# Macaron block on one Trainium2 chip: matmul order in both feed-forward stages, the first scores and one masked key copy rearranged

## Chip, cores and metric

The kernel runs on the 8 cores of one Trainium2 chip, the same program on each, one batch element (256 tokens of 128 features) per core. The cores don't exchange anything. The time is the device time of the slowest core in microseconds (us).

## The reference, cut to what matters

```python
x = x + 0.5 * ffn(layernorm(x))         # up 128->512, gelu, down 512->128
x = x + attn(layernorm(x))              # 16 heads of 8, causal, softmax, shared WO
x = x + 0.5 * ffn(layernorm(x))         # the same weights as the first
# ffn(x): h = gelu(butterfly(x @ W_exp + b_exp, up) + up_bias)
#         y = butterfly(h, down) @ W_con + b_con + down_bias
```

The butterflies (nine stages of 2x2 mixes over 512 features) are linear, so the kernel folds them on the chip into one up weight `WUP` (128x512) and one down weight `WDN` (512x128) before the first FFN uses them. Layer norm has no affine part. Everything is float32 in and out.

## The kernel before, in words

A core holds its 256 tokens as two halves of 128 (`U` = 2, called u = 0 and u = 1). All engines run instruction lists written out by hand, each in its own order, tied by semaphores; the order of the lists is what sets the schedule.

**Fold of the weights** (to about 14 us): tables, products and TensorE multiplications make `WUP` and `WDN`. `fold_down` (line 929) makes the two halves of `WDN`; VectorE (line 711) and ScalarE (line 498) copy one half each out of PSUM.

**First FFN.** `up(0, u, k)` (line 910) is one 128x128x128 float32 matmul, `gelu(0, u, k)` (line 492, ScalarE) takes its result to `HT`, `down(0, u, k)` (line 919) adds one of four chunks into the output bank of half u. A float32 matmul shows as two PE rows. TensorE's order is: four ups of half 0, the fold of `WDN`, two ups of half 1, the four downs of half 0, the other two ups of half 1, the four downs of half 1. The downs take chunks 0, 1, 2, 3, while the gelus come in the order 0, 2, 1, 3.

**Second layer norm.** VectorE runs, in this order: residual of half 0 (line 721), its statistics (lines 608 and 614), the same for half 1, then the normalisations of half 0 and half 1 (line 618). GpSimd makes 1/sqrt of the variance (`rstd_half`, line 369). TensorE fills its wait with `warm(5)` (line 854: multiplications of ones, 512 columns, whose result nobody reads), transposes half 0 (line 865), and runs `warm(1)`. ScalarE copies the transposed half to `XNT` (line 444).

**Keys, queries, values.** Index 0 and 1 are the two halves of tokens for the first stack of eight heads, 2 is the second stack of heads over all tokens. TensorE: `keys(0)`, `queries(0)`, transpose of half 1, `keys_second(0)`, `values(0)`, `warm(2)`, `keys(1)`, `queries(1)`, `keys_second(1)`, `values(1)`, `scores(0)`, `queries(2)`, `scores(1)`. `high_k` and `high_q` (lines 507 and 512, ScalarE) write a rounded copy, `low_k` and `low_q` (lines 734 and 741, VectorE) the rest that the rounding left. K is then copied once per head with the other heads' rows zeroed: `MASKS` deals these copies to VectorE (line 750), ScalarE (line 520) and GpSimd (line 420), the last four heads go by DMA from SyncE. An engine counts its copies up in order, and `scores(i)` waits for the highest count that its heads need (`masks_for`).

```python
MASKS = {"vector": [(0, (0,)), (1, (0,)), (0, (1,)), (1, (1,))],
         "scalar": [(2, (0,)), (3, (0,)), (2, (1,)), (3, (1,))],
         "gpsimd": [(h, (half,)) for half in range(2) for h in (4, 5, 6, 7)] + [(h, BOTH) for h in (8, 9, 10, 11)]}
```

**Attention.** Thirteen steps of up to four heads: `scores(i)` (lines 1000 and 1003), the negated row maxima (line 762, VectorE), exponentials (line 540, ScalarE), transposes of the probabilities (line 1024), copies to SBUF (lines 770 and 548), product with V (line 1042). Step 0 is heads 0 to 3 of query half 0; step 6 is the first that needs heads 8 to 11, and so all of GpSimd's copies. Just after the maxima of step 0, VectorE adds the bias to V (line 804) and runs `low_k(2)`.

**Second FFN.** After the output projection (line 1082), the third layer norm goes half by half, half 0 on ScalarE (line 582), half 1 on VectorE (line 618). TensorE: transpose of half 0, `warm(2)`, four ups of half 0 (line 910), two downs (line 919), the transpose of half 1 (line 865), two downs, a wait for half 1 in `XNT`, four ups, four downs. ScalarE: four gelus of half 0, the copy of the transposed half 1 to `XNT` (line 444), four gelus of half 1. VectorE: the residuals (line 721), after which SyncE writes each half out (line 332).

Of the kernel before, what the change touches and what calls it, by code (L numbers as in the profile page):

```python
# [13 lines left out]
S, D, H = 256, 128, 16  # L14
DH = D // H
HID = 4 * D
C = HID // D
LOW = D.bit_length() - 1
U = S // 128
# [10 lines left out]
for n, (u, g) in enumerate(UNITS):  # L30
# [1 line left out]
    STEPS += [(n, range(a, b)) for a, b in zip(cuts, cuts[1:])]  # L32

BOTH = (0, 1)
MASKS = {"vector": [(0, (0,)), (1, (0,)), (0, (1,)), (1, (1,))],
         "scalar": [(2, (0,)), (3, (0,)), (2, (1,)), (3, (1,))],
         "gpsimd": [(h, (half,)) for half in range(2) for h in (4, 5, 6, 7)] + [(h, BOTH) for h in (8, 9, 10, 11)]}
BY_DMA = range(12, 16)
DMAS = 2 * len(BY_DMA)

# [16 lines left out]
FOLD_AFTER = 5  # L57
OT_ON_VECTOR = LAST - 2
WARMUP = 11
WARM_LN = (5, 1, 2)  # L60
WARM_END = (1, 2)
DIAGONALS = [(half, c, a) for half in range(2) for c in range(2) for a in range(2)]
CHUNKS = [2 * a + c for c in range(2) for a in range(2)]
# [57 lines left out]
def build(nc, x, tables, w_exp, w_con, w_qk, w_v, w_o, cols, rows, out):  # L121
    ctx = ExitStack()
    with ctx:
# [3 lines left out]
        def sem(name):  # L127
            return ctx.enter_context(nc.semaphore(name))


        X = [sb(f"X{n}", [128, U, D]) for n in range(3)]
# [4 lines left out]
        XNT = sb("XNT", [128, S])  # L136
# [77 lines left out]
        vs_zero = sem("vs_zero")  # L214
# [6 lines left out]
        xn_act = sem("xn_act")  # L221
        xnt_done = sem("xnt_done")
        xnt_ready = sem("xnt_ready")
        inside_ready = sem("inside_ready")
        e_up_ready = sem("e_up_ready")
        e_both_ready = sem("e_both_ready")
# [24 lines left out]
        down_done = sem("down_done")  # L251
        x_ready = sem("x_ready")
# [181 lines left out]
        def _(act):  # L434
# [7 lines left out]
            def copy_xnt(n, u, sign=1.0):  # L442
                act.wait_ge(xnt_done, U * n + u + 1)
                act.activation(XNT[:, u * 128:(u + 1) * 128], XNT_BANK[n][u][:, 0:128], ACT.Copy, scale=sign).then_inc(xnt_ready, 1)
# [138 lines left out]
            copy_xnt(2, 0, -1.0)  # L583
            for k in range(C):
                gelu(1, 0, k)
            copy_xnt(2, 1)
            for k in range(C):
                gelu(1, 1, k)

# [1 line left out]
        def _(dve):  # L591
# [6 lines left out]
            def stats(n, halves):  # L598

                for u in halves:  # L600
                    moments(n, u)
                for u in halves:
                    aggregate(n, u)
# [12 lines left out]
            def normalise(n, u):  # L616
                dve.wait_ge(rs_ready, U * n + u + 1)
                dve.tensor_scalar(XN[:, u, :], X[n][:, u, :], MV[:, u, 0:1], RS[:, u:u + 1],
                                  ALU.subtract, ALU.mult).then_inc(xn_ready, 1)
# [97 lines left out]
            def residual(n, u, ps, done, dst, ready):  # L717

                dve.wait_ge(xb_ready, U * n + u + 1)
                dve.wait_ge(*done)  # L720
                dve.tensor_tensor(dst[:, u, :], XB[n][:, u, :], ps[:, 0:D], ALU.add).then_inc(ready, 1)

            for u in range(U):
                residual(0, u, FFN_DOWN[0][u], (down_done, u + 1), X[1], x_ready)
                stats(1, [u])
            for u in range(U):
                normalise(1, u)

            def low_k(n):

                a, at = KQ_OF[n]
                low = slice(HALF_ROWS, D)
                dve.wait_ge(k_high, n + 1)
                dve.scalar_tensor_tensor(KS[low, a, at], K_AT[n][low, :], COL[low, COL_BK + a:COL_BK + a + 1],  # L734
                                         KS[low, a, at].bitcast(F32), ALU.add, ALU.subtract).then_inc(k_low, 1)

            def low_q(n):

                a, at = KQ_OF[n]
                dve.wait_ge(q_high, n + 1)  # L740
                dve.scalar_tensor_tensor(QP[:, a, 1, at], Q_AT[n], BQS[:, a:a + 1], QP[:, a, 0, at].bitcast(F32),
                                         ALU.add, ALU.subtract).then_inc(q_low, 1)

            def masked_k(wanted):

                at = slice(wanted[0] * 128, (wanted[-1] + 1) * 128)
                dve.wait_ge(k_low, wanted[-1] + 1)
                for h, halves in MASKS["vector"]:
                    if halves == wanted:
                        dve.tensor_scalar(KM[:, h, at], KS[:, h // HPS, at], HM[:, h % HPS:h % HPS + 1], None, ALU.mult).then_inc(km_dve, 1)  # L750

            dve.wait_ge(biases_ready, 1)
            for n in range(U):
                low_k(n)
                low_q(n)
                masked_k((n,))

            def maxima(i):

# [39 lines left out]
            for i in range(len(STEPS) + 1):  # L799
                if i < len(STEPS) - 1:  # L800
                    maxima(i)
                if i == 0:
                    dve.wait_ge(qkv_done, V_DONE)
                    dve.tensor_tensor(VS[:, :, :, 0:DH], V_AT.rearrange("p (u h d) -> p u h d", u=U, d=DH),
                                      ROW[:, ROW_BV, :].rearrange("p (h d) -> p h d", d=DH).unsqueeze(1).to_broadcast([128, U, H, DH]),
                                      ALU.add).then_inc(v_ready, 1)
                    low_k(2)
                n = unit_ends(i - FOLD_AFTER)
                if n == 4:

                    copy_p(i - 2)
                    zh(n)
                elif n is not None:
                    zh(n, lambda: copy_p(i - 2))
                elif i == len(STEPS):
                    copy_ot(OT_ON_VECTOR)
                    copy_p(i - 2)
                elif i >= 2:
                    copy_p(i - 2)
                if i == 2:  # L820
                    low_q(2)
                if i == len(STEPS) - 2:
                    maxima(i + 1)
# [19 lines left out]
            moments(2, 1)  # L843
            aggregate(2, 1)
            normalise(2, 1)
            residual(2, 0, FFN_DOWN[1][0], (down_done, U + 1), Y, y_ready)
            residual(2, 1, FFN_DOWN[1][1], (down_done, U + 2), Y, y_ready)

        @block.tensor
        def _(pe):  # L850
# [53 lines left out]
            def up(n, u, k):  # L904

                c = CHUNKS[k]
                if u and (n == 0 or k >= C // 2):

                    pe.wait_ge(gelu_done, C * U * n + k + 1)
                pe.matmul(FFN_UP[n][k][:, 0:128], WUP[:, c * 128:(c + 1) * 128], XNT[:, u * 128:(u + 1) * 128],  # L910
                          start=True, stop=True).then_inc(up_done, 1)

            def down(n, u, k):

                c = CHUNKS[k] if n else k
                pe.wait_ge(gelu_done, C * (U * n + u) + CHUNKS.index(c) + 1)
                if n == 0 and u == 0 and c % 2 == 0:
                    pe.wait_ge(wdn_act if c else wdn_dve, 1)
                ins = pe.matmul(FFN_DOWN[n][u][:, 0:D], HT[:, c, u * 128:(u + 1) * 128], WDN[:, c, :],  # L919
                                start=k == 0, stop=k == C - 1)  # L920
                if k == C - 1:
                    ins.then_inc(down_done, 1)
# [14 lines left out]
                up(0, 0, k)  # L937
            for nb in range(2):
                fold_down(nb)
            for k in range(C // 2):  # L940
                up(0, 1, k)
            for k in range(C):
                down(0, 0, k)
            for k in range(C // 2, C):
                up(0, 1, k)
            for k in range(C):
                down(0, 1, k)

            def keys(n):
                a, at = KQ_OF[n]  # L950
# [2 lines left out]
            def queries(n):  # L953
                a, at = KQ_OF[n]
                return pe.matmul(Q_AT[n], WQS[:, a, :], XNT[:, at], start=True, stop=True)

            def keys_second(u):
                at = slice(u * 128, (u + 1) * 128)
                return pe.matmul(K_AT[2][:, at], WQK[:, 2 * STACKS - 1, :], XNT[:, at], start=True, stop=True)

            def values(u):
                return pe.matmul(V_AT[:, u * D:(u + 1) * D], XNT[:, u * 128:(u + 1) * 128], WV[:, :], start=True, stop=True)
# [14 lines left out]
            pe.wait_ge(xnt_ready, U + 2)  # L977
            keys(1).then_inc(qkv_done, 1)
            queries(1).then_inc(qkv_done, 1)
            keys_second(1).then_inc(qkv_done, 1)  # L980
            values(1).then_inc(qkv_done, 1)

            def scores(i):

# [100 lines left out]
            for i in range(len(STEPS)):  # L1085
                scores(i)
                if i == 0:
                    queries(2).then_inc(qkv_done, 1)
                if i >= 2:
                    transposed_p(i - 2)  # L1090
                if unit_ends(i - FOLD_AFTER) is not None:
                    transposed_o(unit_ends(i - FOLD_AFTER))
                if unit_ends(i - PV_AFTER) is not None:
                    pv(unit_ends(i - PV_AFTER))
# [21 lines left out]
            pe.wait_ge(xnt_ready, 2 * U + 1)  # L1116
            for k in range(C):
                up(1, 0, k)
            for k in range(C // 2):
                down(1, 0, k)  # L1120
            transposed_x(2, 1)
            for k in range(C // 2, C):
                down(1, 0, k)
            pe.wait_ge(xnt_ready, 2 * U + 2)
            for k in range(C):
                up(1, 1, k)
            for k in range(C):
                down(1, 1, k)

# [78 lines left out]
```

## Time and profile before

| what | value |
|---|---|
| median of 3 runs (range) | 55.63 us (55.56 to 55.83) |
| the profiled execution's own time | 55.7 us |
| its span, slowest core (core 1) | 54.1 us (cores 53.3 to 54.1) |
| busy: PE / VectorE / ScalarE / GpSimd | 89% / 62% / 69% / 46% |
| granted TensorE clock, all cores | 0.995 to 1.000 |

The span runs from the first to the last instruction of a core; the profiled execution's own time holds 1.6 us more than that. Rows of the trace give a start and a duration, both in us from the span's start. Matmuls are pipelined, so a PE row's duration is longer than what it takes from the next one: a group's duration less that of one row, divided by the count less one, is the pace.

### The profile page before, as it was taken

What the parts mean: (1) busy time and instruction counts of PE and PEld (TensorE: products, weight loads), DVE (VectorE), ACT (ScalarE), POOL (GpSimd) and SP (SyncE); (2) the same over time, 40 slices, a digit from 0 to 9 for tenths busy, and PEclk for the clock granted to TensorE, in tenths of its full rate; (3) what the DMA queues carried; (4) which work ended last, traced back from release to release, by engine and by line L of the source; (5) the groups of instructions that cost most, each with busy time, mean ns of one, the idle gap of its engine ahead of it and who ended that gap; (6) DMA issues with size and microseconds to landing.
All of it is one profiled execution on the core that took longest, in us unless ns stands there. A gap on an engine that the chain in (4) does not pass through costs nothing.

```text
span 54.1 us, 1452 instructions; the slowest of 8 cores (53.3 to 54.1 us)
## 1 busy us (share of the span) xinstructions
PE 48.4 (89%) x351; PEld 34.5 (64%) x351; DVE 33.5 (62%) x108; ACT 37.2 (69%) x109; POOL 25.1 (46%) x56
## 2 busy tenths in 40 slices
PE   1999997998998959987999999999999999799920
PEld 1333886897897237952666768767785665498910
DVE  0519936939804634799987963994999676522020
ACT  0828569898459626779989769888777877273800
POOL 3797199099795140999999740000000007150000
PEclk9999999999999999999999999999999999999999
DMA  0399977000000000000000000000000000000101
GB/s 0 79 243 177 277 179 211 2 0 6 0 12 12 0 0 0 0 0 0 6 12 12 12 6 12 0 0 0 0 0 12 6 0 0 0 0 6 48 0 48
DMA packets 1720, 1.87 MB, mean 34 GB/s; under 512 B 368, under 2 KB 1200, under 8 KB 1712
## 3 DMA queue, kind: packets, MB, share of 16 engines
q1 hardware_dynamic: 1568, 1.76, 13.3%
q8 instruction: 3, 0.05, 0.4%
q10 hardware_dynamic: 144, 0.02, 0.2%
q14 instruction: 5, 0.04, 0.2%
HBM read 1.58 MB, written 0.13 MB: 32 GB/s over the span
## 4 chain that ended last, share of the span: by engine, by line
PE 69%; DVE 9%; ACT 8%; issue 7%; POOL 1%; DVEq 0%; ACTq 0%; POOLq 0%
PE P L1024 11%; PE P L854 10%; PE P L1003 8%; PE P L919 8%; PE P L1042 7%; PE P L910 5%; PE P L1000 4%; PE P L898 3%; PE P L872 3%; PE P L929 3%; PE P L880 2%; ACT PX L540 2%; PE P L1071 2%; DVE DN L672 2%; ACT KS L507 1%
## 5 line engine op out<-in xcount | busy, mean ns | idle before, releaser
L540 ACT ACTIVATE PX<-P,NM 128x128 f32<-128x128 f32 (+1 forms) x32 | 11.3, 421 | 1.6 <-DVE NM L762 1.2
L762 DVE TENSOR_REDUCE NM<-P 128x2 f32<-128x512 f32 (+2 forms) x13 | 8.3, 646 | 2.8 <-PE P L1003 2.6
L369 POOL TENSOR_TENSOR RS<-MV,HALF 128x1 f32<-128x1 f32 x4 | 2.2, 558 | 16.2 <-DVE MV L614 16.2
L420 POOL TENSOR_SCALAR KM<-KS,HM 128x128 fp32r<-128x128 f32 (+1 forms) x12 | 8.4, 718 | 2.1 <-DVE KS L734 2.1
L1003 PE MATMUL P<-KM,QP 128*128 128x512 f32 (+1 forms) x26 | 9.1, 434 | 0.0
L854 PE MATMUL P<-const-bfloat16-1.0 128*128 128x512 bf16 x22 | 8.1, 505 | 1.1 <-PEq L1168 1.1
L1024 PE MATMUL P<-IDF,PX 128*128 128x128 f32 x48 | 7.5, 275 | 0.4 <-ACT PX L540 0.4
L1024 PEld LDWEIGHTS P<-IDF,PX 128*128 128x128 f32 x48 | 5.6, 140 | 2.6 <-issue 1.7
L492 ACT ACTIVATE HT<-P,BUP 128x128 f32<-128x128 f32 x16 | 4.7, 366 | 2.1 <-PE P L910 2.1
L770 DVE COPY PT<-P 128x512 f32<-128x512 f32 (+1 forms) x9 | 5.6, 617 | 0.0
L854 PEld LDWEIGHTS P<-const-bfloat16-1.0 128*128 128x128 bf16 x22 | 2.6, 124 | 3.9 <-issue 3.5
L919 PE MATMUL P<-WDN,HT 128*128 128x128 f32 x32 | 4.9, 287 | 0.2 <-ACT HT L492 0.2
L910 PE MATMUL P<-XNT,WUP 128*128 128x128 f32 x32 | 4.5, 280 | 0.1
L919 PEld LDWEIGHTS P<-WDN,HT 128*128 128x128 f32 x32 | 4.2, 190 | 0.5 <-issue 0.3
L910 PEld LDWEIGHTS P<-XNT,WUP 128*128 128x128 f32 x32 | 4.0, 191 | 0.8 <-issue 0.8
L1003 PEld LDWEIGHTS P<-KM,QP 128*128 128x128 f32 x26 | 4.3, 193 | 0.1
L1042 PE MATMUL P<-PT,VS 128*32 128x128 f32 x88 | 4.3, 281 | 0.0
L1000 PE MATMUL P<-MSK,IDB 128*128 128x256 bf16 (+2 forms) x13 | 3.9, 303 | 0.1
L449 ACT ACTIVATE DIAG<-IDF,COL 128x128 f32<-128x128 f32 x8 | 2.5, 390 | 1.2 <-DMA COL<-cols 1.2
L548 ACT ACTIVATE PT<-P 128x512 f32<-128x512 f32 x4 | 2.4, 597 | 1.1 <-PE P L1024 1.0
L399 POOL TENSOR_SCALAR PARTD<-DN,COL 128x128 f32<-128x128 f32 x4 | 2.4, 616 | 1.3 <-DVE DN L672 1.3
L1042 PEld LDWEIGHTS P<-PT,VS 128*32 128x32 f32 x88 | 2.1, 108 | 1.3 <-issue 1.3
(115 smaller groups left out, 88.4 us busy)
## 6 DMA issues: line engine op xcount, KB each, us to landing
WEXP<-w_exp SPq DMA_DIRECT2D x1, 258.0 KB, 3.9
WCON<-w_con SPq DMA_DIRECT2D x1, 256.0 KB, 5.0
WQK<-w_qk SPq DMA_DIRECT2D x1, 256.0 KB, 5.7
ROW<-rows SPq DMA_DIRECT2D x1, 256.0 KB, 5.7
TAB<-tables SPq DMA_DIRECT2D x1, 176.0 KB, 2.9
X<-x SPq DMA_DIRECT2D x1, 128.0 KB, 4.1
WO<-w_o SPq DMA_DIRECT2D x1, 128.0 KB, 5.6
KM<-KS SPq DMA_DIRECT2D x8, 8.0 KB
```

Of the source, the lines that this page charges most:

```text
L420: pool.tensor_scalar(KM[:, h, at], KS[:, h // HPS, at], HM[:, h % HPS:h % HPS + 1], None, ALU.mult).then_inc(km_pool, 1)
L492: act.activation(HT[:, c, u * 128:(u + 1) * 128], FFN_UP[n][k][:, 0:128], ACT.Gelu, bias=BUP[:, c:c + 1])\
L540: ins = act.activation(PX[:, i % 2, n * keys:(n + 1) * keys], S_BANK[i % 3][:, n * keys:(n + 1) * keys], ACT.Exp, bias=NM[:, i % 3, n:n + ...
L762: dve.tensor_reduce(NM[:, i % 3, 0:n], S_BANK[i % 3][:, 0:width(i)].rearrange("p (n k) -> p n k", n=n), AX.X, ALU.max, negate=True).then_i ...
L770: dve.tensor_copy(PT[:, i % PT_BUFS, 0:width(i) // 128, :], PT_BANK[i % 2][:, 0:width(i)].rearrange("p (n q) -> p n q", q=128)).then_inc(p ...
L854: pe.matmul(bank[:, :], ONES[:, 0:128], ONES, start=True, stop=True)
L910: pe.matmul(FFN_UP[n][k][:, 0:128], WUP[:, c * 128:(c + 1) * 128], XNT[:, u * 128:(u + 1) * 128], start=True, stop=True).then_inc(up_done, 1)
L919: ins = pe.matmul(FFN_DOWN[n][u][:, 0:D], HT[:, c, u * 128:(u + 1) * 128], WDN[:, c, :], start=k == 0, stop=k == C - 1)
L1000: pe.matmul(by_tile[:, 1::2, :] if u else by_tile, IDB[:, :], MSK[:, 0:len(heads), :], start=True, stop=False, skip_group_check=True)
L1003: ins = pe.matmul(ps[:, 0:width(i)], QP[:, a, part, u * 128:(u + 1) * 128], KM[:, HPG * g + heads.start:HPG * g + heads.stop, 0:(u + 1) * ...
L1024: ins = pe.transpose(PT_BANK[i % 2][:, n * 128:(n + 1) * 128], PX[:, i % 2, n * 128:(n + 1) * 128], IDF[:, :])
L1042: ins = pe.matmul(OT_BANK[n % 3][quadrant(r), 0:128], VS[:, keys, HPG * g + r, :], PT[:, i % PT_BUFS, (r - heads.start) * (u + 1) + keys, ...
```

## The change

It has three places. In the first FFN all four ups of half 1 stand ahead of the downs of half 0, and the filler before the second layer norm's transpose is 8 multiplications long where it was 5. In the attention's start `keys_second(1)` and `values(1)` stand behind `scores(0)`, and the masked key copy of head 1, half 0, is the first of GpSimd's list where it was the second of VectorE's. In the second FFN the transpose of half 1 stands behind the first down where it was behind the second, its copy to `XNT` is VectorE's where it was ScalarE's, and three of half 1's ups stand ahead of the last down of half 0. The rewritten loops of VectorE give the same order as before, and the new wait for `vs_zero` is for a memset of the kernel's start.

```diff
-MASKS = {"vector": [(0, (0,)), (1, (0,)), (0, (1,)), (1, (1,))],
+MASKS = {"vector": [(0, (0,)), (0, (1,)), (1, (1,))],
-         "gpsimd": [(h, (half,)) for half in range(2) for h in (4, 5, 6, 7)] + [(h, BOTH) for h in (8, 9, 10, 11)]}
+         "gpsimd": [(1, (0,))] + [(h, (half,)) for half in range(2) for h in (4, 5, 6, 7)] + [(h, BOTH) for h in (8, 9, 10, 11)]}
-WARM_LN = (5, 1, 2)
+WARM_LN = (8, 1, 2)
@@ ScalarE
             for k in range(C):
                 gelu(1, 0, k)
-            copy_xnt(2, 1)
@@ VectorE
                     dve.wait_ge(qkv_done, V_DONE)
+                    dve.wait_ge(vs_zero, 1)
@@
             normalise(2, 1)
+            dve.wait_ge(xnt_done, U * 2 + 2)
+            dve.tensor_copy(XNT[:, 128:S], XNT_BANK[2][1][:, 0:128]).then_inc(xnt_dve, 1)
             residual(2, 0, FFN_DOWN[1][0], (down_done, U + 1), Y, y_ready)
@@ TensorE
-            for k in range(C // 2):
+            for k in range(C):
                 up(0, 1, k)
-            for k in range(C):
-                down(0, 0, k)
-            for k in range(C // 2, C):
-                up(0, 1, k)
-            for k in range(C):
-                down(0, 1, k)
+            for u in range(U):
+                for k in range(C):
+                    down(0, u, k)
@@
             queries(1).then_inc(qkv_done, 1)
-            keys_second(1).then_inc(qkv_done, 1)
-            values(1).then_inc(qkv_done, 1)
@@
                 scores(i)
                 if i == 0:
+                    keys_second(1).then_inc(qkv_done, 1)
+                    values(1).then_inc(qkv_done, 1)
                     queries(2).then_inc(qkv_done, 1)
@@
-            for k in range(C // 2):
-                down(1, 0, k)
+            down(1, 0, 0)
             transposed_x(2, 1)
-            for k in range(C // 2, C):
-                down(1, 0, k)
-            pe.wait_ge(xnt_ready, 2 * U + 2)
-            for k in range(C):
-                up(1, 1, k)
+            down(1, 0, 1)
+            down(1, 0, 2)
+            pe.wait_ge(xnt_dve, 1)
+            up(1, 1, 0)
+            up(1, 1, 1)
+            up(1, 1, 2)
+            down(1, 0, 3)
+            up(1, 1, 3)
             for k in range(C):
                 down(1, 1, k)
```

## Rows read from the trace of the kernel before

**Rows 1.** The page's first line and the granted clock in 40 slices.

```profile
span 54.1 us, 1452 instructions; the slowest of 8 cores (53.3 to 54.1 us)
...
PEclk9999999999999999999999999999999999999999
```

**Rows 2.** The chain that ended last: start, duration, engine, tile, line.

```profile
18.75 0.35 DVE XN L618
...
23.62 0.70 DVE NM L762
...
25.68 0.63 PE P L1024 x4
```

**Rows 3.** Timeline from 14 us, TensorE and ScalarE in the first FFN.

```profile
14.50 0.61 PE L910 MATMUL P<-XNT,WUP 128*128 128x128 f32 x4
...
14.95 1.06 PE L919 MATMUL P<-WDN,HT 128*128 128x128 f32 x8
15.04 0.62 ACT L492 ACTIVATE HT<-P,BUP 128x128 f32<-128x128 f32 x2
...
16.84 0.91 PE L919 MATMUL P<-WDN,HT 128*128 128x128 f32 x6 [0.16 <-ACT HT L492]
...
17.58 1.25 PE L854 MATMUL P<-const-bfloat16-1.0 128*128 128x512 bf16 x5
```

**Rows 4.** The same timeline, second layer norm up to its first transpose.

```profile
16.90 0.20 DVE L614 BATCH_NORM_AGGREGATE MV<-ST 128x2 f32<-128x9 f32 x1
...
17.25 0.57 POOL L369 TENSOR_TENSOR RS<-MV,HALF 128x1 f32<-128x1 f32 x1 [0.55 <-DVE MV L614]
...
17.85 0.29 DVE L721 TENSOR_TENSOR X<-XB,P 128x128 f32<-128x128 f32 x1 [0.75 <-PE P L919]
...
18.64 0.20 DVE L614 BATCH_NORM_AGGREGATE MV<-ST 128x2 f32<-128x9 f32 x1
...
19.23 0.30 PE L865 MATMUL P<-IDF,XN 128*128 128x128 f32 x1 [0.40 <-DVE XN L618]
```

**Rows 5.** The same timeline, from the masked keys to the first scores.

```profile
21.53 0.69 ACT L520 ACTIVATE KM<-KS,HM 128x128 fp32r<-128x128 f32 x2
...
22.57 0.81 PE L1003 MATMUL P<-KM,QP 128*128 128x512 f32 x2
...
23.63 0.45 ACT L507 ACTIVATE KS<-P,COL 128x256 fp32r<-128x256 f32 x1
```

**Rows 6.** The masked copies by line: ns min/median/max, first and last start.

```profile
L750 DVE TENSOR_SCALAR KM<-KS,HM x4: 280/299/323, 21.7 to 23.4; 128x128 fp32r<-128x128 f32 x4
...
L420 POOL TENSOR_SCALAR KM<-KS,HM x12: 597/606/919, 21.6 to 29.1; 128x128 fp32r<-128x128 f32 x8, 128x256 fp32r<-128x256 f32 x4
```

**Rows 7.** Timeline of TensorE, the scores of step 6.

```profile
30.85 0.39 PE L1000 MATMUL P<-MSK,IDB 128*128 128x512 bf16 x1
```

**Rows 8.** Timeline from 43 us, second FFN from half 1's normalisation.

```profile
47.79 0.40 DVE L618 TENSOR_SCALAR XN<-X,MV,RS 128x128 f32<-128x128 f32 x1 [0.80 <-POOL RS L369]
48.16 0.72 PE L919 MATMUL P<-WDN,HT 128*128 128x128 f32 x4
...
48.71 0.27 PE L865 MATMUL P<-IDF,XN 128*128 128x128 f32 x1
...
49.08 0.28 ACT L444 ACTIVATE XNT<-P 128x128 f32<-128x128 f32 x1 [0.22 <-PE P L865]
...
49.50 1.13 PE L910 MATMUL P<-XNT,WUP 128*128 128x128 f32 x8
...
49.94 2.68 SPq L332 DMA_DIRECT2D out<-Y  x2
50.05 1.14 ACT L492 ACTIVATE HT<-P,BUP 128x128 f32<-128x128 f32 x4 [0.70 <-PE P L910]
...
50.57 1.23 PE L919 MATMUL P<-WDN,HT 128*128 128x128 f32 x8
```

**Rows 9.** VectorE's groups by form: the other 128x128 copy out of PSUM.

```profile
L826 DVE COPY ZT<-P 128x128 f32<-128x128 f32 x1 | 0.3, 292 | 0.4 <-PE P L1075 0.4
```

More of the change, by code:

```diff
@@ L223, in build @@
         xnt_ready = sem("xnt_ready")
+        xnt_dve = sem("xnt_dve")
         inside_ready = sem("inside_ready")
@@ L721, in residual @@
                 dve.tensor_tensor(dst[:, u, :], XB[n][:, u, :], ps[:, 0:D], ALU.add).then_inc(ready, 1)
-            for u in range(U):
-                residual(0, u, FFN_DOWN[0][u], (down_done, u + 1), X[1], x_ready)
-                stats(1, [u])
+            residual(0, 0, FFN_DOWN[0][0], (down_done, 1), X[1], x_ready)
+            stats(1, [0])
+            residual(0, 1, FFN_DOWN[0][1], (down_done, 2), X[1], x_ready)
+            stats(1, [1])
             for u in range(U):
@@ L752, in _ @@
             dve.wait_ge(biases_ready, 1)
[L753 to L756, printed above, removed]
+            low_k(0)
+            low_q(0)
+            masked_k((0,))
+            low_k(1)
+            low_q(1)
+            masked_k((1,))
             def maxima(i):
```

## The prediction

> **What bounds the kernel now.** I read the page first: the slowest core's span is 54.1 us, and TensorE has its full clock, the higher of its two levels (2.4 GHz), in every slice [rows 1]. The profiled execution took 55.7 us, 0.07 above the median of the runs (55.63), so 1.6 us lie around the span. I take a saving in the span as a saving in the median.
>
> Then the chain of waits [rows 2]. From the first transposes of probabilities at 25.68 to the output projection it stays on TensorE, so that stretch moves as a block with whatever releases its start. Ahead of it and behind it the chain hops from engine to engine, and there the order of the lists counts. So I read the timeline at the three places of the change. In the first FFN, TensorE stands still from about 16.7 to 16.84 for a gelu whose up was issued only after the downs of half 0 [rows 3]. In the layer norm behind it, half 0 is ready early but is normalised only at 18.75, as VectorE takes half 1's residual and statistics first [rows 2, 4]: the end of the downs of half 1 sets the time. At the first scores the maxima start at 23.62, in VectorE's own order [rows 2]. In the second FFN, TensorE waits for the transposed half 1 until 49.50 [rows 8].
>
> **First FFN: 0.35 us.** The pace of an ungated float32 pass is (1.06 - 0.275)/7 = 0.112 us [rows 3]; 0.275 us is the last row's own length (16.84 to 17.75 is 0.91 for six, the first taking 0.07 more as the engine had stood still). In the new order the 8 passes of the ups of half 1 run from 14.50 to 15.39, those of the downs of half 0 to 16.28, those of half 1 to 17.18, the last result at 17.34. Do the gelus keep up? ScalarE starts the first two at 15.04 and about 15.3, so the other two, whose ups are now done by 15.4, go at about 15.57 and 15.83 and end by 16.2. The downs of half 1 need them from 16.28 on. The stall is gone: 17.75 becomes 17.34, and half 1's residual could start at 17.43 where it started at 17.85 [rows 4].
>
> The price is half 0: its downs end at 16.44 where they ended at 16.01, 0.43 later. Its residual starts at 16.54. From a residual's start to that of the aggregate is 18.64 - 17.85 = 0.79, so the aggregate starts at 17.33, and the next instruction of VectorE can start 0.11 behind it, as half 0's normalisation did behind the aggregate at 18.64 [rows 2, 4]. So half 1's residual starts at 17.44 (ready 17.43), its aggregate at 18.23, and the normalisation of half 0 at 18.34. GpSimd's 1/sqrt started 0.35 after the aggregate and took 0.57 [rows 4]: from 17.33 it is done at 18.25, and the normalisation follows 0.1 later, at 18.35. Both paths meet: 18.35 for 18.75, a gain of 0.40. One step in this rests on a single row: the aggregate at 18.64 lasts 0.20, and the next instruction started at 18.75, ahead of its end [rows 2, 4]. Were each such hand-over to cost the full 0.20, both would be 0.09 later, and the gain 0.22; that is rival B below. The Trainium skill (VectorE: DVE Perf Modes, The DRAIN you can't avoid) says that the next op doesn't start until the pipe is empty after every op; by that the 0.22 would stand, and the trace here disagrees for this pair.
>
> The filler: 8 multiplications at (1.25 - 0.39)/4 = 0.215 take 1.72 us from 17.18, to 18.90 [rows 3]; 0.39 is the length of another row of 512 bfloat16 columns [rows 7]. The transpose's input is there 0.48 after the normalisation's start (18.75 to 19.23) [rows 2, 4], at 18.83, so the longer filler costs 0.07 of the gain, and the transpose itself, no longer after a standstill, ends 0.03 sooner (0.27 for 0.30). Transpose end: 19.53 becomes 19.17. **Gain 0.35**, bounds 0.22 and 0.42. Everything behind it up to the second scores hangs on this transpose and moves along.
>
> **First scores: nothing.** In old times: `scores(0)` starts at about 22.55, right behind `values(1)`, and its last two multiplications run from 22.57 to 23.38 [rows 5]. Without these four passes (0.45 us) TensorE is free at about 22.1, and the masks decide: ScalarE's second ends at 22.22 [rows 5], GpSimd's new one starts at 21.61 and takes 0.60 [rows 6], so about 22.35 with the hand-over of 0.14 seen from XN to the transpose. The scores come 0.2 sooner. But the maxima don't start for the scores: VectorE has its two masks of half 1 ahead, the last starting at 23.4 [rows 6], and the maxima follow at 23.62. The scores' end at 23.38 with 0.1 for the hand-over, 23.48, has slack already. VectorE's dropped mask (0.30) lay in a gap, as its next instruction waits for ScalarE. **Cost or gain 0**, bounds 0 and -0.2. Moved work: `keys_second(1)` and `values(1)` run from 23.0 to 23.45, and the first is read by ScalarE at 23.63 [rows 5], late by nothing; V is added only after the maxima. `queries(2)` ends at 23.9, and `scores(1)` waits for the same masks as before, until about 23.85; at most 0.05 lost, with VectorE busy beyond it.
>
> GpSimd's list is 0.60 longer. Its last copy ended at 29.1 + 0.92 = 30.0 [rows 6]; now 30.6, and with 0.14 TensorE can take it at 30.77. `scores(6)`, which needs it, starts at 30.85 [rows 7]. Cover 0.08; if it is gone, every further 0.1 us of GpSimd is 0.1 us of the block. I cost it at 0, bounds 0 and +0.1.
>
> **Second FFN: 0.17 us.** Half 1 is normalised by 48.19, so its transpose can start at 48.33 [rows 8]. Behind the first down it starts at 48.45 (that down runs from 48.16, its first pass 0.18, its second 0.11), where it started at 48.71: 0.26 sooner. The copy to SBUF on VectorE takes 0.29 [rows 9] against 0.28 on ScalarE [rows 8], so `XNT` is ready 0.25 sooner and the first up goes at 49.25 for 49.50. Two downs fill to about 49.05. The first gelu starts 0.55 after the first up's start, and four take 1.14 where two take 0.62 [rows 3, 8]: 0.26 apart, 0.36 long. The first three come 0.25 sooner, at 49.80, 50.06, 50.32. The fourth up stands behind the last down of half 0: 49.25 + 0.07 + 8 x 0.112 = 50.2, so its second pass ends near 50.6 and its gelu starts at 50.68, 0.15 sooner than 50.05 + 3 x 0.26 = 50.83. The last down waits for that gelu's end (51.04) plus 0.15, starts at 51.2, and ends 0.15 + 0.275 later, at 51.63, for 51.80 [rows 8]. **Gain 0.17**, bounds 0.10 and 0.25. The first half's output is complete 0.9 us later, its DMA goes at about 50.8 for 49.94 and its issue is over long before the second's at about 52.1: nothing lost. VectorE's copy delays nobody, for it waits next for downs.
>
> **Sum.** 0.35 + 0 + 0 + 0.17 = 0.52 us: 55.7 becomes 55.18, and the median 55.63 becomes 55.11. By the bounds: from 0.22 + 0.10 - 0.10 = 0.22 to 0.42 + 0.2 + 0.25 = 0.87.
>
> **Rivals.**
> *A. One of the two gains is eaten.* The second FFN's end is held by four gelus in a row and four downs; if the last up is later than I have it, or the filler and GpSimd hold the layer norm, 0.17 or 0.35 alone is left: 55.28 to 55.46. For it: three bounds meet within 0.1 us at the transpose. Against: each is built from rows of the same instructions. Chance 0.17.
> *B. Hand-overs of VectorE cost their full length.* Then 0.22 + 0.17 = 0.39, 55.24. For it: the residual reads PSUM and I have only one row for an aggregate's follower. Chance 0.08.
> *C. The first scores pay after all.* If the maxima did wait for the scores, 0.2 more: 54.9. Against: 23.48 is ahead of 23.62, and the masks of half 1 stand between. Chance 0.08.
> *D. Slower: GpSimd's masks stretch.* One of them now stands before `scores(0)`, and all thirteen before `scores(6)`. They run beside VectorE's masks. If they took each other's place in SBUF, each of 13 copies longer by d delays `scores(6)` by 13d - 0.08; from d = 0.05 the gain of 0.52 is gone, and at d = 0.08 the kernel stands at 56.1. Against: the eight short copies took 0.597 to 0.61 us with VectorE's masks beside some and not others, and VectorE's took 0.28 to 0.32 [rows 6]. The Trainium skill (SBUF — State Buffer, Who interferes with whom) has a VectorE `tensor_scalar` in a two-port mode and a GpSimd instruction lock each other out for a full instruction; the rows show no such block here. Chance 0.05.
>
> **How the numbers follow.** My own case has 0.62, with 54.95 to 55.3 as its range. The range of 54.85 to 55.45 takes in B, most of A and C, and leaves out D and the worst of A. Half a per cent, 0.28 us, is about what a measurement of this kernel can tell from no change. Faster by more than that: my case, B, C and half of A less some scatter, 0.80. Within it: the rest of A, 0.15. Slower: 0.05.
>
> **What would show it.** In the profile after: no idle of TensorE for a gelu between the ups and the filler, the last down of the first FFN ending near 17.3 (relative to the fold's end at 14.50), the normalisation of half 0 0.35 to 0.4 sooner, the transpose right behind the filler. The maxima of step 0 as far behind the transpose as before, though the scores start 0.2 sooner relative to it. GpSimd's thirteenth copy ending just ahead of `scores(6)`. The transpose of half 1 in the second FFN starting 1.36 us after the first up (1.62 before), and the last down ending 4.5 us after it (4.7 before). I am wrong if GpSimd is what releases `scores(6)`, if the maxima follow the scores, or if the fourth gelu is later than the up order allows.

## The result, and the profile after

The changed kernel takes 55.41 us in the median of 22 runs, beside 55.81 for the kernel before on the same chips; the ratio is 0.9927, with a 95% interval of 0.9908 to 0.9946: 0.41 us less (0.30 to 0.51). The forecast was 0.52 us, or 0.9907.

The page and the chain after; columns as in [rows 2]:

```profile
span 53.6 us, 1458 instructions; the slowest of 8 cores (52.9 to 53.6 us)
...
PEclk9999999999999999999999999999999999999999
```

```profile
14.61 0.89 PE P L916 x8
15.50 1.79 PE P L925 x16
...
23.04 0.28 DVE KM L751
23.32 0.61 DVE NM L765
...
25.30 0.63 PE P L1025 x4
...
48.89 0.91 PE P L916 x6
49.80 0.22 PE P L925 x2
50.02 0.22 PE P L916 x2
50.24 1.08 PE P L925 x8
```

Ups and downs of the first FFN now follow each other without a gelu between them. The maxima of step 0 (line 765) still follow VectorE's mask (line 751), not the scores. At the end TensorE's own work fills the chain from 48.89.

The timeline after, of the first FFN and layer norm; the counterparts are [rows 3, 4]:

```profile
14.44 1.06 PE L916 MATMUL P<-XNT,WUP 128*128 128x128 f32 x8
...
14.98 1.19 ACT L493 ACTIVATE HT<-P,BUP 128x128 f32<-128x128 f32 x4
...
15.34 1.95 PE L925 MATMUL P<-WDN,HT 128*128 128x128 f32 x16
...
17.29 0.20 DVE L614 BATCH_NORM_AGGREGATE MV<-ST 128x2 f32<-128x9 f32 x1
17.34 1.69 PE L860 MATMUL P<-const-bfloat16-1.0 128*128 128x512 bf16 x7
17.45 0.29 DVE L721 TENSOR_TENSOR X<-XB,P 128x128 f32<-128x128 f32 x1
...
18.36 0.34 DVE L618 TENSOR_SCALAR XN<-X,MV,RS 128x128 f32<-128x128 f32 x1
...
18.87 0.28 PE L871 MATMUL P<-IDF,XN 128*128 128x128 f32 x1
```

(One of the filler's eight rows is missing from the record.) Counted from the first up of half 1 (14.50 before, 14.44 after), the downs end at 2.85 for 3.25, the normalisation starts at 3.92 for 4.25, the transpose at 4.43 for 4.73. Second FFN, the counterparts of [rows 8]:

```profile
48.08 0.27 PE L871 MATMUL P<-IDF,XN 128*128 128x128 f32 x1
...
48.45 0.29 DVE L851 COPY XNT<-P 128x128 f32<-128x128 f32 x1 [0.64 <-PE P L871]
...
48.89 0.91 PE L916 MATMUL P<-XNT,WUP 128*128 128x128 f32 x6
49.45 1.26 ACT L493 ACTIVATE HT<-P,BUP 128x128 f32<-128x128 f32 x4 [0.95 <-PE P L916]
...
50.08 1.23 PE L925 MATMUL P<-WDN,HT 128*128 128x128 f32 x8
```

Since starts differ by up to 1.2 us from core to core, I compare three stretches, each the median of the eight cores of a profile: **A** from the first up of half 1 in the first FFN to the first transposes of probabilities, **B** from there to the residual behind the output projection, **C** from the second FFN's first up to the end of its last down. Within a kernel cores agree within 0.04 us, except cores with a longer mask, which are named below, and one core with a lower clock, at the end. Between B and C lie 3.21 us in every kernel. The labels below the second row are the experiments of the next section.

| kernel | A | B | C | ratio to before (95%) |
|---|---|---|---|---|
| before | 11.19 | 18.20 | 4.71 | |
| changed | 10.86 | 18.20 | 4.60 | 0.9927 (0.9908 to 0.9946) |
| ffn1_alone | 10.86 | 18.19 | 4.71 | 0.9961 (0.9934 to 0.9988) |
| ffn1_fill5 | 10.86 | 18.20 | 4.71 | 0.9973 (0.9949 to 0.9998) |
| scores_alone | 11.25 | 18.19 | 4.71 | 1.0006 (0.9980 to 1.0032) |
| ffn2_alone | 11.19 | 18.19 | 4.60 | 0.9975 (0.9951 to 0.9999) |
| after_gp14 | 10.70 | 19.87 | 4.60 | 1.0187 (1.0149 to 1.0225) |
| after_spare | 10.97 | 18.43 | 4.60 | 1.0015 (0.9988 to 1.0043) |
| after_up3 | 10.86 | 18.20 | 4.49 | 0.9885 (0.9850 to 0.9920) |
| after_tfirst | 10.86 | 18.20 | 4.51 | 0.9896 (0.9858 to 0.9933) |
| after_all | 10.86 | 18.19 | 4.39 | 0.9870 (0.9833 to 0.9906) |
| after_all_again | 10.86 | 18.20 | 4.40 | 0.9879 (0.9838 to 0.9920) |
| all_act5 | 10.72 | 18.48 | 4.36 | 0.9951 (0.9915 to 0.9986) |
| all_act5_pad | 10.72 | 18.19 | 4.39 | 0.9885 (0.9842 to 0.9928) |

The change saves 0.33 in A, nothing in B and 0.11 in C: 0.44, within the interval of 0.30 to 0.51.

### The profile page after: what moved, and what is told of

Same layout as the page of the kernel before. It is cut to its first block, busy times and chain, and to the rows that moved or that the text cites. A ratio compares the mean times of both kernels' runs of the same rounds, so it can differ in the third digit from the quotient of the medians.

```text
span 53.6 us, 1458 instructions; the slowest of 8 cores (52.9 to 53.6 us)
## 1 busy us (share of the span) xinstructions
PE 47.8 (89%) x351; PEld 34.6 (64%) x354; DVE 33.5 (62%) x108; ACT 37.0 (69%) x108; POOL 25.6 (48%) x57
## 4 chain that ended last, share of the span: by engine, by line
PE 70%; ACT 9%; DVE 8%; issue 6%; POOL 1%; DVEq 0%; ACTq 0%; POOLq 0%
PE P L860 13%; PE P L1025 11%; PE P L1004 9%; PE P L925 7%; PE P L1043 7%; PE P L916 6%; PE P L1001 3%; PE P L904 3%; PE P L935 3%; ACT PX L541 2%; PE P L1072 2%; PE P L878 2%; DVE DN L672 1%; ACT KS L508 1%; DVE NM L765 1%
## 5 line engine op out<-in xcount | busy, mean ns | idle before, releaser
L421 POOL TENSOR_SCALAR KM<-KS,HM 128x128 fp32r<-128x128 f32 (+1 forms) x13 | 9.0, 718 | 2.1 <-DVE KS L735 2.1
```

Of the source, the lines that this page charges most:

```text
L421: pool.tensor_scalar(KM[:, h, at], KS[:, h // HPS, at], HM[:, h % HPS:h % HPS + 1], None, ALU.mult).then_inc(km_pool, 1)
```

## The experiments

**The parts, each alone.** The first FFN's part, added to the kernel before, with the filler of 8 and of 5:

```diff
-WARM_LN = (5, 1, 2)
+WARM_LN = (8, 1, 2)     # ffn1_alone; unchanged in ffn1_fill5
-            for k in range(C // 2):
+            for k in range(C):
                 up(0, 1, k)
-            for k in range(C):
-                down(0, 0, k)
-            for k in range(C // 2, C):
-                up(0, 1, k)
-            for k in range(C):
-                down(0, 1, k)
+            for u in range(U):
+                for k in range(C):
+                    down(0, u, k)
```

> Only the first FFN's part: all four ups of half 1 ahead of the downs of half 0, filler of 8. Landmark: from the first up of half 1 to the first transposes of probabilities, 11.18 us in the kernel before (14.50 to 25.68), 10.86 in the changed one (14.44 to 25.30). Theory (this part makes the whole of that 0.32, the first scores nothing): 10.86, and the time 0.3 us below the kernel before. Rival (the moved keys and values or the moved mask carry part of it): 10.9 to 11.1. The second FFN, from its first up to the end of its last down, stays at 4.71.

> The same order of ups and downs, but the filler stays at 5 multiplications. Theory: the filler of 8 holds the transpose of half 0, which with 5 starts 0.48 after the normalisation, 0.04 to 0.07 sooner; the landmark (up of half 1 to the probabilities' transposes) is 10.80. Rival (the filler keeps TensorE's clock up): the granted clock of some slices between 17 and 25 us falls to half and the landmark grows by 0.2 or more.

A is 10.86 with this part alone: all of the 0.33 is its own. With a filler of 5 the transpose starts 4.40 after the first up for 4.43, but the maxima 4.39 behind it for 4.37, and A is the same 10.86, not the expected 10.80. The transpose lasts 0.30 after a standstill and 0.27 right behind the filler, so it gets back the 0.03 that it starts later. So the filler costs nothing, which I had not expected, and leaving it short costs no clock either (0.999 to 1.000 on every core): neither the price nor the need that I gave it showed.

The attention's part and the second FFN's part, each added to the kernel before. The attention's edit (the second FFN's is the last part of the change, as it stands there):

```diff
-MASKS = {"vector": [(0, (0,)), (1, (0,)), (0, (1,)), (1, (1,))],
+MASKS = {"vector": [(0, (0,)), (0, (1,)), (1, (1,))],
-         "gpsimd": [(h, (half,)) for half in range(2) for h in (4, 5, 6, 7)] + [(h, BOTH) for h in (8, 9, 10, 11)]}
+         "gpsimd": [(1, (0,))] + [(h, (half,)) for half in range(2) for h in (4, 5, 6, 7)] + [(h, BOTH) for h in (8, 9, 10, 11)]}
-            keys_second(1).then_inc(qkv_done, 1)
-            values(1).then_inc(qkv_done, 1)
...
+                    keys_second(1).then_inc(qkv_done, 1)
+                    values(1).then_inc(qkv_done, 1)
                     queries(2).then_inc(qkv_done, 1)
```

> Only the attention's start: keys_second(1) and values(1) behind scores(0), head 1's mask of half 0 on GpSimd. Theory: scores(0) starts 0.15 to 0.2 sooner after the transpose of half 0, the maxima of step 0 start 0.39 after VectorE's first mask of half 1 as before, and the landmark stays at 11.18 within 0.03; the time is the same as before. GpSimd's last copy ends 0.60 later and scores(6) isn't moved. Rival 1 (the scores do release the maxima): landmark 11.0. Rival 2 (GpSimd's longer list holds scores(6)): from the probabilities' transposes to the residual behind the output projection more than 18.20 us.

> Only the second FFN's part: transpose of half 1 behind one down, its copy on VectorE, three ups ahead of the last down of half 0. Theory: from its first up to the end of its last down 4.60 us as in the changed kernel (4.71 before), the rest as before, so 0.1 us below the kernel before in time, which the timing can hardly tell. Rival (part of the gain there came from what the other parts left): 4.65 or more.

The first scores start 0.07 sooner behind VectorE's first `low_k`, and the maxima not at all: they start 2.55 behind it on four cores, as in the kernel before on all eight. On the other four they start at 2.66, and A is 11.30 there, 0.11 above the kernel before; I had expected it within 0.03. VectorE's masks on one core of each kind (line 750; ns min/median/max, first and last start), core 0 and core 2 of this run:

```profile
L750 DVE TENSOR_SCALAR KM<-KS,HM x3: 278/283/318, 21.5 to 23.2; 128x128 fp32r<-128x128 f32 x3
```

```profile
L750 DVE TENSOR_SCALAR KM<-KS,HM x3: 276/317/394, 21.5 to 23.2; 128x128 fp32r<-128x128 f32 x3
```

and GpSimd's thirteen beside them, on the same two cores:

```profile
21.36 9.01 POOL L420 TENSOR_SCALAR KM<-KS,HM 128x128 fp32r<-128x128 f32 x13 [2.08 <-DVE KS L734]
```

```profile
21.36 8.89 POOL L420 TENSOR_SCALAR KM<-KS,HM 128x128 fp32r<-128x128 f32 x13 [2.08 <-DVE KS L734]
```

Where VectorE's last mask takes 0.39 for 0.28, GpSimd's list is 0.12 shorter: one of the two waits for the other, and which one differs from core to core. On GpSimd it is the fourth copy, the one that runs beside VectorE's last mask, that takes 0.74 or 0.62. The kernel before has it too; its fourth copy on core 1, where the other seven short ones take 0.60 to 0.61:

```profile
L420 POOL TENSOR_SCALAR KM<-KS,HM x1: 744/744/744, 23.4 to 23.4; 128x128 fp32r<-128x128 f32 x1
```

The Trainium skill (SBUF — State Buffer, Who interferes with whom) says that a VectorE instruction in a two-port mode and a GpSimd instruction exclude each other, and that the one that issues first keeps the other blocked for its whole length. The trace agrees that one of them waits; here it costs the waiting one 0.11 to 0.12 us, less than the 0.28 or 0.60 that the other takes. The longer mask is on 1 of 32 cores in the four kernels without GpSimd's first mask (before, ffn1_alone, ffn1_fill5, ffn2_alone) and on 13 of 56 in those with it and with two VectorE masks for half 1, 10 of these in two kernels (scores_alone and after_spare); whether the moved mask makes it more frequent stays open. C is 4.60 with the second FFN's part alone.

**How thin is GpSimd's cover?** Two edits to the changed kernel:

```diff
# after_gp14
-MASKS = {"vector": [(0, (0,)), (0, (1,)), (1, (1,))],
+MASKS = {"vector": [(0, (0,)), (0, (1,))],
-         "gpsimd": [(1, (0,))] + [(h, (half,)) for half in range(2) for h in (4, 5, 6, 7)] + [(h, BOTH) for h in (8, 9, 10, 11)]}
+         "gpsimd": [(1, (0,)), (1, (1,))] + [(h, (half,)) for half in range(2) for h in (4, 5, 6, 7)] + [(h, BOTH) for h in (8, 9, 10, 11)]}
# after_spare: between GpSimd's ninth and tenth mask, a result nobody reads
+                    pool.tensor_scalar(SPARE[:, :], KS[:, 0, 0:128], HM[:, 0:1], None, ALU.mult)
```

> The changed kernel with one more masked copy (head 1, half 1) taken from VectorE and put second in GpSimd's list, 14 copies. It asks how thin the cover of scores(6) is. Theory (cover 0.1 us, the scores of step 6 wait for GpSimd's last copy): GpSimd's last copy ends 0.60 later, scores(6) starts 0.45 to 0.5 later relative to the probabilities' first transposes, and all behind it too: 18.20 us from those transposes to the residual behind the output projection becomes 18.6 to 18.7. The maxima of step 0 may start up to 0.2 sooner, as VectorE has one mask fewer, so the time is 0.2 to 0.5 above the changed kernel's. Rival (TensorE makes up for a wait there): 18.2 to 18.3.

> The changed kernel with one useless GpSimd copy of the same kind (0.60 us, into a spare tile) between its ninth and tenth masked copies, so that only the last four, which scores(6) needs, come later; it repeats the question of the run with 14 copies without that run's flaw, in which GpSimd stood still for keys of half 1. Theory (scores(6) has about 0.1 us of cover left in the changed kernel, and a wait behind it is paid in full): from the probabilities' first transposes to the residual behind the output projection 18.20 us becomes 18.65 to 18.75, and the time is 0.5 above the changed kernel's. Rival (the cover is thicker or the block makes up for it): 18.2 to 18.4.

The first missed, by a flaw of its own: the second mask needs keys of half 1, and GpSimd stood still for them. The rest of its list moved by 1.5 us, and B by 1.67 where I had expected 0.4 to 0.5:

```profile
21.41 0.61 POOL L421 TENSOR_SCALAR KM<-KS,HM 128x128 fp32r<-128x128 f32 x1 [2.09 <-DVE KS L735]
22.91 8.84 POOL L421 TENSOR_SCALAR KM<-KS,HM 128x128 fp32r<-128x128 f32 x13 [0.89 <-DVE KS L735]
```

The second has no such gap, and there the profile names GpSimd at the scores of step 6 (line 1004 in this kernel):

```profile
27.20 3.62 POOL L422 TENSOR_SCALAR KM<-KS,HM 128x256 fp32r<-128x256 f32 x4
```

```profile
30.96 0.38 PE L1004 MATMUL P<-MSK,IDB 128*128 128x512 bf16 x1 [0.17 <-POOL KM L422]
```

GpSimd's last copy ends 5.27 behind the first transposes of probabilities on six cores (those with the longer mask) and B is 18.43; on the other two it ends 5.49 behind them and B is 18.64. Both say that B grows once this end passes 5.04, and the 0.22 between the two ends shows as 0.21 in B. In the changed kernel it is 4.91, in the kernel before 4.33: the cover went from 0.71 to 0.13, and what goes past it is paid in full. The expected 18.65 to 18.75 was too high, as the cover is 0.13 for 0.1 and the longer mask on six cores shortens GpSimd's list. With the useless 0.6 us the time is that of the kernel before (1.0015, 0.9988 to 1.0043); the longer mask's 0.11 in A has a part in that.

after_gp14 shows two things more. With one VectorE mask fewer ahead of them, the maxima start 4.21 behind the transpose for 4.37: VectorE's masks hold them in the changed kernel. The scores end 4.05 behind the transpose in both, now only 0.16 ahead of the maxima, which is probably why less than a whole mask (0.28) is won. And GpSimd's last copy, at 6.42, is 1.38 past 5.04, while B grew by 1.67. The other 0.29 sits at the copy of the transposed Z of half 0 on VectorE (line 830), which starts 0.41 after its wait is over (core 2):

```profile
43.34 0.02 DVEq L829
43.36 0.41 issue
43.77 0.07 DVE ZT L830
```

**What bounds the second FFN now?** On the changed kernel, the last up one place forward, the transpose of half 1 one place forward, and both together with a filler of 7 for 8 (in after_all):

```diff
# after_tfirst, after_all
+            transposed_x(2, 1)
             down(1, 0, 0)
-            transposed_x(2, 1)
# after_up3, after_all
-            down(1, 0, 3)
             up(1, 1, 3)
+            down(1, 0, 3)
```

> The changed kernel with the last up of half 1 ahead of the last down of half 0 in the second FFN. Theory (the fourth gelu, held by its up, is what the last down waits for): that gelu starts 0.1 us sooner, after the third, and the last down ends 4.45 to 4.50 us after the first up, where it is 4.60 in the changed kernel. Rival (TensorE's own work is the bound there): 4.58 to 4.60.

> The changed kernel with the transpose of half 1 ahead of the first down of half 0. Theory: the transpose starts as soon as the normalised half is there, 1.24 us after the first up for 1.37, the copy and the ups of half 1 follow 0.12 sooner, and the last down ends 4.50 after the first up for 4.60. Rival (the first down, now late by 0.25, makes TensorE's work the bound, since the downs that filled the wait no longer fit): 4.60 or more.

> Both of these together, and a filler of 7 in place of 8. Theory: 0.04 us from the filler, and the last down 4.35 to 4.45 after the first up; 0.25 us below the changed kernel, 0.65 below the kernel before. Rival (TensorE's work bounds the second FFN once gelus and transpose are out of the way): 4.5, and 0.5 below the kernel before.

Each gives what its own theory said, 0.11 and 0.09, and together 0.21: C is 4.39. The filler of 7 gives nothing (A stays 10.86) where I had expected 0.04. The first is the fourth gelu, which now comes directly behind the third. The second FFN of the version with both, core 2:

```profile
46.16 1.13 PE L916 MATMUL P<-XNT,WUP 128*128 128x128 f32 x8
...
48.28 1.10 PE L916 MATMUL P<-XNT,WUP 128*128 128x128 f32 x8
48.82 1.14 ACT L493 ACTIVATE HT<-P,BUP 128x128 f32<-128x128 f32 x4 [0.88 <-PE P L916]
```

The four gelus are back to 1.14 us from 1.26. At 0.987 this version is faster than the kernel before. That it is faster than the changed one is shown by C on all eight cores and hardly by the ratios: its interval, 0.9833 to 0.9906, ends just below that of the changed kernel, and on repetition (after_all_again) it ends at 0.9920, inside it.

**One mask less on VectorE.** To that version:

```diff
-MASKS = {"vector": [(0, (0,)), (0, (1,)), (1, (1,))],
-         "scalar": [(2, (0,)), (3, (0,)), (2, (1,)), (3, (1,))],
+MASKS = {"vector": [(0, (0,)), (0, (1,))],
+         "scalar": [(2, (0,)), (3, (0,)), (1, (1,)), (2, (1,)), (3, (1,))],
# all_act5_pad also, at VectorE's start
+            dve.tensor_scalar(SPARE[:, :], IDF[:, 0:1], IDF[:, 1:2], None, ALU.mult)
```

> The version with the three further edits (transpose first, last up sooner, filler of 7), and in it VectorE's last mask ahead of the first maxima (head 1, half 1) moved to ScalarE, in front of ScalarE's two of half 1. Theory (VectorE's masks hold the first maxima): the maxima start 0.16 sooner after the transpose of half 0 (4.23 for 4.39 or 4.40), ScalarE, now busy 0.3 longer ahead of them, gives the exponentials 0.05 to 0.1 of that, so the landmark from the first up of half 1 to the probabilities' transposes is 10.77 to 10.82 for 10.86; scores(1) starts 0.1 later and holds nothing. Rival (ScalarE takes it all back, or scores(1) is what is late next): 10.86 or more. Second FFN as before it, 4.39.

> The version with ScalarE's fifth mask, and one tiny VectorE instruction (128x1, 0.16 us) put at the very start, where VectorE has nothing to do. There the maxima came 0.2 sooner, but the copy of the transposed Z of half 0 on VectorE started 0.41 us after its wait was over, while the 16 KB instruction transfer of that queue ran between 41.5 and 42.0 (in the version without the move at 40.5 to 41.0), and all behind it was 0.28 late. Theory (one instruction fewer moved the refill of VectorE's instructions onto that copy): with the count restored the refill is back at 40.5 to 41.0, the stretch from the probabilities' transposes to the residual behind the output projection is 18.20 us for 18.48, and the landmark before it stays at 10.72; the time is 0.14 below the version with three edits, some 55.0 beside a kernel before of 55.8. Rival (the lateness comes from the masks' new places): 18.48 again.

> The version with three edits once more, beside the one above on the same chip: 0.987 of the kernel before, within its interval of 0.983 to 0.991, and the landmarks 10.86, 18.20 and 4.39 as in its first run.

A fell by more than expected, 0.14, but B rose by 0.28, far from the edit, as in after_gp14. The chain of waits on core 2 of all_act5:

```profile
41.45 0.27 PE P L1076
41.73 0.03 issue
41.75 0.02 DVEq L829
41.77 0.41 issue
42.19 0.07 DVE ZT L830
```

The wait of line 829 is over at 41.77, VectorE has nothing before it, and the copy behind it starts at 42.19. A queue of kind "instruction" moves a 16 KB block near there, which had made me suspect it. The share of DMA in the half microseconds in which the block starts, core 2 of all_act5 and of after_gp14 (columns: stretch, its length, VectorE busy and count, granted clock, DMA share, GB/s):

```profile
41.50:42.00 0.50, 0.00 (x0) 1.00 0.11 33
```

```profile
42.50:43.00 0.50, 0.50 (x2) 1.00 0.12 33
```

With one tiny instruction added to VectorE's list, 40 us ahead of that copy, B is 18.19, the gap is 0.05 and A stays 10.72: the masks' new places are not the cause, the number of instructions ahead is. after_gp14, which also has one VectorE mask fewer, agrees: the gap is 0.41 on all eight cores of both kernels, and 0.04 to 0.05 on every core of the twelve others.

That the copy waited for the transfer is not shown, and the traces speak against it. By the DMA records the block starts 0.08 us before the wait is over on core 2 of all_act5 and 0.58 before it on core 2 of after_gp14, yet the gap is 0.41 on both. On the first it takes 0.92, and so is still under way when the copy starts. In all_act5_pad it starts at 41.16 on core 2, not between 40.5 and 41.0 as I had put it, and is under way too when the copy starts at 41.80, without a gap. What VectorE stands still for stays open. The 0.14 gained in A is too small for the ratios: 0.9885 for the padded version, 0.9879 for the one without the move.

## Why the prediction was right, and where not

The sign, the size within its range and the places of the gain held: it is the first FFN's order and the second FFN's transpose, and the first scores give nothing. Six steps were off in size or wrong:

- **First FFN, 0.35.** Measured 0.33. The stall went as worked out (downs end at 2.85, forecast 2.84). The residual of half 1 started 0.16 behind the aggregate's start, where I had taken 0.11 from the one row there was: part of rival B. The normalisation gained 0.33, not 0.40. The section of the Trainium skill that the forecast cites there (VectorE: DVE Perf Modes, The DRAIN you can't avoid) adds that a next op that is not held back for the one ahead starts earlier; the rows agree, with starts 0.11 and 0.16 behind that of an aggregate of 0.20. That the term came so close is in part luck: 0.07 less at the normalisation and a filler without its 0.07 nearly cancel.
- **The filler's 0.07.** It costs nothing; A is 10.86 with 5, 7 and 8. The transpose starts 0.03 later for it and is 0.03 shorter.
- **First scores 0.2 sooner.** They came 0.07 sooner relative to VectorE's `low_k`: TensorE starts 0.25 behind the end of ScalarE's mask of head 3, not 0.14. It doesn't matter for the time, as said.
- **Rival D's evidence.** "The rows show no such block here" was wrong: min, median and max of one line hid GpSimd's fourth copy, which takes 0.74 in the kernel before, on the very core that I read, where I had put all eight at 0.61 at most. One core in 32 without the moved mask shows VectorE's longer mask instead. That the rival didn't come holds all the same: the price is 0.11 to 0.12 at one place, not thirteen times.
- **GpSimd's cover, 0.08.** Measured 0.13, and with it the forecast's "at 0" held.
- **Second FFN, 0.17.** Measured 0.11, the term of the sum that was most mis-sized: ups 0.02 later than forecast (2.18 behind the first up, forecast 2.16), last gelu 0.04 later (3.63, forecast 3.59), last down 0.06 later (4.60, forecast 4.54). after_up3 shows that this gelu was what the last down waited for, as argued.

Together 0.44 for 0.52 by the trace, and 0.41 by the runs.

## What to carry to other kernels

Price a reordering on the engine that receives the work late, too: here VectorE took half 0 0.4 us later, and it cost only 0.06 us, because the normalisation of half 0 stood behind half 1's statistics anyway. Those 0.06 are half 1's residual, which starts 0.16 behind the end of the downs for 0.10, as VectorE is still at half 0's aggregate. When work moves to an idle engine's queue, find the last item of that queue that anybody waits for, and its distance: 46% busy hid a cover that fell from 0.71 to 0.13 us. And look at every stretch after a small edit, for its effect can sit 20 us behind it.

## What the runs showed of the hardware

- VectorE and GpSimd copies from the same tile that overlapped took turns: 0.39 for 0.28 us on VectorE, or 0.74 for 0.62 on GpSimd.
- One VectorE instruction fewer made a copy 20 us later start 0.41 us after its wait, in two kernels and on all their cores, at a price of 0.28 us; one more at the start of VectorE's list took it away.
- In all_act5 one core's granted clock was down in 7 of 12 runs. TensorE stood still for 0.63 us there ahead of the third norm's first transpose (0.34 in the same kernel without the moved mask, core 2). after_gp14 has 0.63 too and no lower clock in its 4 runs, so what brings the fall stays open. The profiled core 5 was at the lower level, 1.2 GHz, from 46.5 to past 49, after TensorE had been busy for 0.37 of the microsecond from 44.5 to 45.5; its C was 5.61 for 4.36 (columns as above, with PE for VectorE):

```profile
44.50:45.00 0.50, 0.32 (x2) 1.00 0.00 0
45.00:45.50 0.50, 0.05 (x1) 1.00 0.00 0
45.50:46.00 0.50, 0.50 (x3) 1.00 0.00 0
46.00:46.50 0.50, 0.41 (x3) 0.96 0.00 0
46.50:47.00 0.50, 0.50 (x4) 0.50 0.00 0
47.00:48.00 1.00, 1.00 (x7) 0.50 0.00 0
```
